# Attention stage of a language-model tower: paired embedding turns, the reciprocals' copy moved to VectorE, and rows centred and scaled on GpSimd

### What does this kernel compute?

```python
h = emb_weight[hash(x)] @ proj_weight.T * scale              # 64 x 128 x 256
z = layernorm(h)
q, k = split(z @ W_qk); v = z @ W_v                          # 8 heads, 64 (q, k) and 32 (v) wide
attn = softmax(q @ k.T * 64 ** -0.5 + conv[:, clipped_distance])
h = h + (attn @ v) @ W_out + b_out
h = h + ffn(layernorm(h))

def act_qdq(x):                                              # one scale for the whole tensor
    scale = max(max(abs(x)) / 32767, 1e-12)
    return clip(round(x / scale), -32768, 32767) * scale
def ffn(x):                                                  # w_* in blocks of 32 at 4 bits
    x = act_qdq(x)
    up, gate = act_qdq(x @ w_up.T), act_qdq(x @ w_gate.T)
    gate = act_qdq(gate * u16(sigmoid(gate)))
    return act_qdq(gate * up) @ w_down.T
```

### What was edited?

Raw rows of two sequences are turned together (two 128x128 turns a group in place of four 128x64), so that `eT` holds two sequences on the two halves of the partitions. The raw turns move from slot 0 to slot 1; the quadratic products move from slot 1 to slot 2 and into the banks of the probabilities, and VectorE multiplies them after the row maximum of slot 2. Value copies and key copies take two banks at once. The copy to `inv_T` goes from ScalarE to VectorE, the normalising of embedding rows from VectorE to GpSimd. Rows of `h2` are centred and scaled in place by GpSimd after their store, and one absolute maximum a group replaces the maximum and the minimum; the feed-forward scales with one number.

```diff
             def turn_raw(G, par):
 
                 wait(pe, gathered[par], gathered_count(G, par))
-                unit_ready(G - 2, RAW)
+                wait(pe, front_read, before(G - 2, RAW))
                 pe.sem_inc(raw_wait, 1)
-                for s in range(GS):
-                    last = pe.transpose(ps_f[0:ED, RAW % 2, s * P:(s + 1) * P], a["emb_rows"][:, par, s, :],
+                for k in range(GS // 2):
+                    last = pe.transpose(ps_f[:, 1, k * P:(k + 1) * P],
+                                        a["emb_rows"][:, par, 2 * k:2 * k + 2, :].rearrange("p u d -> p (u d)"),
                                         t["ident32"][:, :])
                 last.then_inc(front_done, 1)
 
-            def quadratic(G, q4):
+            def quadratic(G, q4, ps_z):
 
                 pe.wait_ge(front_read, before(G - 2, RAW) + 1)
                 wait(pe, z_times_e, G)
                 for s in range(GS):
-                    last = pe.matmul(ps_f[:, 1, s * ED:(s + 1) * ED], eT[:, q4, s * P:(s + 1) * P], a["c"][:, :],
-                                     start=True, stop=True)
+                    k = s // 2
+                    last = pe.matmul(ps_z[:, s % 2, k * ED:(k + 1) * ED], eT[half(s), q4, k * P:(k + 1) * P],
+                                     a["c"][half(s), :], start=True, stop=True)
                 last.then_inc(z_done, 1)
 
             def turn_normal(G):
 
                 pe.wait_ge(x_normed, G + 1)
-                if is_seq((G + 1) * GS):
-                    pe.wait_ge(z_times_e, G + 2)
-                unit_ready(G - 1, NORMAL)
+                if not (isinstance(G, int) and G == 0):
+                    pe.wait_ge(front_read, before(G - 1, V) + 1)
                 for s in range(GS):
-                    last = pe.transpose(ps_f[:, NORMAL % 2, s * P:(s + 1) * P],
...
                 if s == 0 and is_seq(g * GS):
-                    return [lambda: values(g, par), (lambda: turn_raw(g + 2, par)) if raw else None]
+                    return [lambda: values(g, par), None, None]
                 if s == 1 and nxt:
-                    return [(lambda: quadratic(g + 2, (q4 + 2) % 4)) if raw else None, lambda: turn_normal(g + 1)]
+                    return [None, None, lambda: turn_rows(g, par, raw)]
                 if s == 2 and nxt:
-                    return [lambda: keys(g + 1, 1 - par, K0), None]
+                    return [lambda: keys(g + 1, 1 - par, K0),
+                            (lambda: quadratic(g + 2, (q4 + 2) % 4, ps_p)) if raw else None, None]
                 if s == 3 and nxt:
-                    return [lambda: keys(g + 1, 1 - par, K2), None]
-                return [None] * 2
+                    return [lambda: keys(g + 1, 1 - par, K2), None, None]
+                return [None] * 3
+
+            def turn_rows(g, par, raw):
+                if raw:
+                    turn_raw(g + 2, par)
+                turn_normal(g + 1)
...
+                        pe.wait_ge(front_read, before(g, V) + 1)
                     pe.wait_ge(p_copied, n - 1)
+                    if front[1]:
+                        front[1]()
                     wait(pe, o_normed, n - 2)
                     mix(s % 2, par if s > 1 else 1 - par, (s - 2) % GS).then_inc(mixed, 1)
                 if is_seq(n - 3):
@@ -597,11 +603,13 @@
                         last = pe.matmul(ps_y[:, 0:DM], oT[:, (s + 1) % 2, k * P:(k + 1) * P], a["wo"][:, k, :],
                                          start=False, stop=k == DT - 1)
                     last.then_inc(projected, 1)
-                if front[1]:
-                    front[1]()
+                if front[2]:
+                    front[2]()
                 if is_seq(n - 1):
                     b = (s + 1) % 2
                     pe.wait_ge(exped, n)
+                    if s == 2 and is_seq((g + 2) * GS):
+                        pe.wait_ge(z_times_e, g + 3)
...
-                act.copy(eT[:, q4, :], ps_f[0:ED, RAW % 2, :]).then_inc(front_read, 1)
+                act.copy(eT[:, q4, :], ps_f[:, 1, 0:GT // 2]).then_inc(front_read, 1)
 
             def copy_normal(G, par):
                 unit(G - 1, NORMAL)
 
                 wait(act, scores, (G - 1) * GS)
-                act.copy(xT[:, par, :], ps_f[:, NORMAL % 2, :]).then_inc(front_read, 1)
+                act.copy(xT[:, par, :], ps_f[:, 0, :]).then_inc(front_read, 1)
 
             def copy_keys(G, par, k):
                 unit(G - 1, k)
-                act.copy(kT[:, par, k - K0, :], ps_f[:, k % 2, :]).then_inc(front_read, 1)
-
-            def copy_values(G, par, k):
-                if k == V0:
-
-                    wait(act, mixed, (G - 1) * GS)
-                unit(G, k)
-                pairs_of_v = v[:, par, :, :, :].rearrange("p (a u) h d -> p a u (h d)", u=2)
-                act.copy(pairs_of_v[:, :, k, :], ps_f[:, k, :].rearrange("p (a f) -> p a f", f=DM)).then_inc(front_read, 1)
+                pair = (k - K0) * 2
+                act.copy(kT[:, par, pair:pair + 2, :], ps_f[:, :, :]).then_inc(front_read, 1)
+
+            def copy_values(G, par):
+
+                wait(act, mixed, (G - 1) * GS)
+                unit(G, V)
+                act.copy(v[:, par, :, :, :].rearrange("p (a u) h d -> p u a (h d)", u=2),
+                         ps_f[:, :, :].rearrange("p u (a f) -> p u a f", f=DM)).then_inc(front_read, 1)
 
             def front_units(g, s, par, q4):
 
                 nxt, raw = is_seq((g + 1) * GS), is_seq((g + 2) * GS)
                 if s == 0 and is_seq(g * GS):
-                    return [lambda: copy_values(g, par, V0), lambda: copy_values(g, par, V1)] + (
-                        [lambda: copy_raw(g + 2, (q4 + 2) % 4)] if raw else [])
+                    return [lambda: copy_values(g, par)]
                 if s == 1 and nxt:
-                    return [lambda: copy_normal(g + 1, 1 - par)]
+                    return ([lambda: copy_raw(g + 2, (q4 + 2) % 4)] if raw else []) + [lambda: copy_normal(g + 1, 1 - par)]
                 if s == 2 and nxt:
-                    return [lambda: copy_keys(g + 1, 1 - par, K0), lambda: copy_keys(g + 1, 1 - par, K1)]
+                    return [lambda: copy_keys(g + 1, 1 - par, K0)]
                 if s == 3 and nxt:
-                    return [lambda: copy_keys(g + 1, 1 - par, K2), lambda: copy_keys(g + 1, 1 - par, K3)]
+                    return [lambda: copy_keys(g + 1, 1 - par, K2)]
                 return []
 
             def slot(g, s, q4):
@@ -716,10 +723,6 @@
                     act.wait_ge(p_turned, n)
                     wait(act, mixed, n - 2)
                     act.copy(pT[:, b, :, :].rearrange("p (u q) j -> p u (q j)", u=2), ps_p[:, :, :]).then_inc(p_copied, 1)
-                if is_seq(n - 2):
-                    act.wait_ge(inv_turned, n - 1)
-                    wait(act, o_normed, n - 2)
-                    act.copy(inv_T[:, :], ps_o[:, DT * P:2 * DT * P]).then_inc(inv_copied, 1)
...
+            def normalise(G, par):
+                pool.wait_ge(rstd_step, G * 3 + 3)
+
+                if not (isinstance(G, int) and G == 0):
+                    pool.wait_ge(front_done, before(G - 2, NORMAL) + 1)
+                pool.tensor_tensor(x_dup[:, :, :, :],
+                                   a["emb_rows"][:, par, :, :].unsqueeze(2).to_broadcast([P, GS, 2, ED]),
+                                   rs1[:, :].unsqueeze(2).unsqueeze(3).to_broadcast([P, GS, 2, ED]),
+                                   ALU.mult).then_inc(x_normed, 1)
...
+            def normalise_h2(G):
+
+                group = h2[:, bass.ts(G, GS), :]
+                mean = t["mean_var"][:, bass.ts(G, GS), 0].unsqueeze(2).to_broadcast([P, GS, DM])
+                rstd = t["rstd"][:, bass.ts(G, GS)].unsqueeze(2).to_broadcast([P, GS, DM])
+                pool.wait_ge(h2_saved, (G + 1) * 16)
+                pool.sem_inc(carried, 1)
+                pool.tensor_tensor(group, group, mean, ALU.subtract).then_inc(centred, 1)
+                pool.wait_ge(centred, G + 1)
+                pool.wait_ge(rstd2_step, G * 2 + 2)
+                pool.sem_inc(carried, 1)
+                pool.tensor_tensor(group, group, rstd, ALU.mult).then_inc(normalised2, 1)
+
             def slot(g, s, q4):
                 par = q4 % 2
                 n = g * GS + s
                 if s == 0 and is_seq(n + GS):
                     rstd_of_h(g + 1)
+                    normalise(g + 1, 1 - par)
                 if is_seq(n + 3 * GS):
 
                     if s == 1:
@@ -792,9 +819,11 @@
                         gather(1 - par, s)
                 if s == 3 and is_seq(n - 4):
                     rstd_of_h2(g - 1)
+                    normalise_h2(g - 1)
 
             def front0():
                 rstd_of_h(0)
+                normalise(0, 0)
...
-            def multiply_z(G, par):
+            def multiply_z(G, par, ps_z):
                 dve.wait_ge(z_done, G + 1)
                 wait(dve, var1_done, G)
```

(127 more changed lines are left out.)

18 lines of the change are left out of this document (7 added, 11 removed).

### What does the profiler show before the change?

How to read it: one execution, slowest core, us unless ns; L and a number is a source line. 1 busy time by engine, 2 the same in 40 slices (tenths; PEclk the granted TensorE clock), 3 DMA queues, 4 the chain that set the end, 5 groups by cost and what they waited for, 6 DMA issues and landing times.

```text
span 993.3 us, 17975 instructions
## 1 busy us (share of the span) xinstructions
PE 892.5 (90%) x5800; PEld 537.6 (54%) x5800; DVE 796.9 (80%) x1116; ACT 693.2 (70%) x1534; POOL 160.1 (16%) x203
## 2 busy tenths in 40 slices
PE   5779999998999999838999999999889999499998
PEld 4446666665666666513444444444334444388887
DVE  3758888887888888845777679999989999878884
ACT  2379999998999999812433368888879999433332
POOL 4322223332222210000000013333300000000000
PEclk9989999999999999978999999999999999799999
DMA  7000000000000010004666687888555666666672
GB/s 240 11 7 28 28 28 29 29 29 29 27 27 27 31 41 22 22 26 142 246 231 244 222 282 270 283 281 283 217 190 191 199 196 206 243 215 231 222 238 68
DMA packets 62134, 138.61 MB, mean 140 GB/s; under 512 B 22209, under 2 KB 33793, under 8 KB 61953
## 3 DMA queue, kind: packets, MB, share of 16 engines
q1 hardware_dynamic: 59600, 135.64, 39.8%
q0 software_dynamic: 2048, 2.10, 1.1%
q10 hardware_dynamic: 432, 0.22, 0.1%
HBM read 65.59 MB, written 68.16 MB: 135 GB/s over the span
## 4 chain that ended last, share of the span: by engine, by line
PE 32%; DMA 8%; ACT 5%; DVE 4%; issue 3%; POOL 2%; SPq 1%; DVEq 0%; ACTq 0%; POOLq 0%
PE ps_c L1539 19%; PE ps_c L1185 13%; DMA work<-gate_scratch 7%; POOL work L1279 2%; ACT work L1238 1%; ACT work L1241 1%; DVE big L1317 1%; ACT wgate_hl L1244 1%; SPq L1098 1%; DVE big L1342 0%; DVE xq_hl L1386 0%; DMA work<-level_scratch 0%; DMA work<-work 0%; DVE wgate_hl L1359 0%; DVE wgate_hl L1324 0%
## 5 line engine op out<-in xcount | busy, mean ns | idle before, releaser
L1539 PE MATMUL ps_c<-xq_hl,wup_hl 128*128 (+1 forms) x1152 | 256.2, 383 | 10.4 <-DVE amax L1312 6.3
L710 ACT ACTIVATE lg<-lg,row_max 128x128 f32<-128x128 f32 x512 | 198.2, 395 | 1.7 <-issue 1.7
L1539 PEld LDWEIGHTS ps_c<-xq_hl,wup_hl 128*128 128x128 f16 x1152 | 111.8, 98 | 153.8 <-DVE amax L1312 12.7
L1185 PE MATMUL ps_c<-wdown_hl,work 128*128 128x256 f16 x1152 | 127.5, 275 | 7.5 <-DVE work L1393 7.5
L1539 PE MATMUL ps_c<-xq_hl,wgate_hl 128*128 (+1 forms) x576 | 127.0, 385 | 7.0 <-DVE xq_hl L1297 7.0
L1185 PEld LDWEIGHTS ps_c<-wdown_hl,work 128*128 128x128 f16 x1152 | 113.4, 98 | 21.6 <-issue 7.8
L1207 ACT COPY big<-ps_c 128x1536 f32<-128x1536 f32 x32 | 46.0, 1439 | 102.3 <-PE ps_c L1539 102.3
L1251 ACT CAST work<-xq_hl 128x1536 f16<-128x1536 int16 x32 | 47.1, 1472 | 81.8 <-DVE xq_hl L1386 81.8
L710 ACT ACTIVATION_READ_ACCUMULATOR lg<-lg,row_max 128x1 f32 x512 | 99.2, 194 | 0.0
L1539 PEld LDWEIGHTS ps_c<-xq_hl,wgate_hl 128*128 128x128 f16 x576 | 56.9, 99 | 76.9 <-DVE xq_hl L1297 7.3
L1279 POOL TENSOR_SCALAR work<-work 128x1536 uint16<-128x1536 f32 x32 | 47.0, 1470 | 235.0 <-ACT work L1217 149.3
(11 more groups left out here) (180 smaller groups left out, 1406.4 us busy)
## 6 DMA issues: line engine op xcount, KB each, us to landing
gate_scratch<-big SPq DMA_DIRECT2D x32, 768.0 KB, 3.3
work<-gate_scratch SPq DMA_DIRECT2D x32, 768.0 KB, 4.4
level_scratch<-work SPq DMA_DIRECT2D x32, 384.0 KB, 2.6
work<-level_scratch SPq DMA_DIRECT2D x32, 384.0 KB, 3.4
qu_scratch<-work SPq DMA_DIRECT2D x32, 384.0 KB, 2.5
xq_hl<-qu_scratch SPq DMA_DIRECT2D x16, 768.0 KB, 5.8
h_scratch<-big SPq DMA_DIRECT2D x16, 512.0 KB, 2.6
xq_hl<-h_scratch SPq DMA_DIRECT2D x16, 512.0 KB, 6.6
```

What stands on the lines that cost most here:

```text
L710: last = act.activation(lg[:, b, q, :], lg[:, b, q, :], ACT.Exp, bias=row_max[:, b, q:q + 1], accum_out=sums[:, b, q:q + 1])
L1185: last = pe.matmul(ps_c[b % 2][:, s // 2, s % 2 * DM:(s % 2 + 1) * DM], o_hl[:, b % 2, xh, k * GT + s * P:k * GT + (s + 1) * P], t["wdown" ...
L1539: last = pe.matmul(ps[:, f, :], w[:, wh, k, cols], xq[:, xh, k, tok], start=i == 0, stop=i == len(terms) - 1)
```

### What were the times without the change?

| | |
|---|---|
| time, median of 3 | 998.34 us (995.56 to 999.87) |
| profiled execution: its time, its span | 995.07 us, 993.3 us |
| busy over the span: TensorE, VectorE, ScalarE, GpSimd | 90%, 80%, 70%, 16% |
| busy in the stretch 300 to 360 us (attention), of 60 us: TensorE, VectorE, ScalarE, GpSimd | 56.39, 49.56, 55.66, 15.99 us |
| granted TensorE clock in that stretch | 1.00 |
| VectorE, mean of one: scores plus bias, row maximum, `oT` | 1215, 1210, 423 ns |
| VectorE's row maximum in a third slot, by the timeline | 252.21 to 253.43 us |
| ScalarE, mean of one: probabilities' copy (two banks) | 1012 ns |
| GpSimd, mean of one: 128x1536 TENSOR_SCALAR of the feed-forward | 1470 ns |
| store of one group of `h2` (512 KB), median from issue to landing | 2.6 us |

### Faster or slower?

New time over old: 0.9773, so faster.

The changed kernel takes 974.75 us (median of 4 runs, 973.9 to 976.21) against 997.62 us of the kernel before beside it (median of 4, 995.56 to 999.87): ratio 0.9773, 95% interval 0.975 to 0.9796, 22.9 us less. The profiled execution took 975.29 us, its span is 973.5 us; that is 19.8 us less than the profiled execution of before, which was the shortest of its runs.

What follows compares the result with a forecast made beforehand. The prediction took the attention stage to be bound by a loop between ScalarE and TensorE, not by either engine's total. Its terms, -17 - 16 + 19 + 2.5, gave about -12 us: 986 us, range 974 to 996.

Steps and rivals of the forecast that it cites:

- Reciprocals' copy: Attention loop: moving this copy off ScalarE saves 0.26 us in each of 64 slots, 17 us.
- Raw turns held behind the value copies: First slot of each group: raw turns one slot later and one value copy save 1.0 us in 16 groups, 16 us.
- The third slot: Third slot of each group: probabilities' turns wait for VectorE's multiplication of the quadratic product, 1.2 us a group, 19 us given back.
- The end of attention: Last group: waits for its store, two GpSimd passes over 1024 elements and the maximum, an estimated 4 us more.
- the scale chain: After attention: a shorter scale chain takes 1.5 us off the added 4 us.
- The feared other side: Attention slots: GpSimd's passes stretch VectorE, which sets slots at 1 us more each group; near 1014 us; chance of slower 0.11.

### Why the prediction of about 12 us less was right in its direction and half the size

**What made the kernel faster** is shown by undoing it: with the reciprocals' copy put back on ScalarE the kernel took 986.69 us, with the raw embedding turns put back into the first slot of each group 989.84 us, with both 1002.09 us, against 974.75 us with neither (995 to 998 us before the change). In ratios to the kernel before, the two parts are worth 12.7 and 15.3 us, and together 28.2. They took work out of a loop that ScalarE and TensorE run once a sequence: eight exponentials, the turns of the probabilities, their copy. In the rows, slots went from 5.54 to 5.28 us by the first part, and the first slot of a group from 6.52 to 6.25 by the first alone and on to 5.28 with the second. What the first part alone brings was also measured directly: the kernel before with only that copy moved to VectorE took 986.95 us, 10.3 us less, with none of GpSimd's new work.

**Reciprocals' copy, forecast 17 us: right in its price by slot, for too many slots.** I took 0.26 us from each of 64 slots, since that copy held the next exponential back by that much. Ordinary slots went from 5.54 to 5.28 us. Undone in the changed kernel it cost 12.7 us, since third slots, which TensorE's own work keeps at 5.69 us, did not feel it; in the profiles up to 2.8 us of that is the stall told below. Tried alone on the kernel before it gave 10.3 us, since second slots there were full of TensorE's work. No run shows the full 17 us from this part alone.

**Raw turns held behind the value copies, forecast 16 us: right, for three groups too many.** I put 1.0 us on 16 groups. The first slots became 18.5 us shorter in all: 4.2 us of that is the reciprocals' copy (16 times 0.26), 12.5 us the hold, which only 13 groups have, and 1.8 us a single stall of ScalarE (below). With the turns put back the loss was 15.3 us.

**The third slot, forecast to give back 19 us: this is the step that failed.** I reckoned 1.2 us a group, because the quadratic product moves there and the next turns of the probabilities must wait until VectorE, after its row maximum, has multiplied it. The wait for that product is there, but it is far smaller than I made it, and it is not alone: TensorE's own work, with the product's passes in that slot, ends at almost the same time. The third slots took 91.63 us in 16 groups, 7.2 us above 16 ordinary ones of 5.28 (13 of the groups have the product). A usual third slot, from the timeline of the kernel after:

```profile
318.65 1.19 DVE L894 TENSOR_REDUCE x_peak<-big 128x4 f32<-128x1024 f32 x1
...
318.92 1.13 PE L581 MATMUL ps_scores<-kT,xT 64*128 64x512 f32 x4
...
322.24 1.13 PE L603 MATMUL ps_y<-wo,oT 128*128 128x256 f32 x4
...
322.93 0.41 DVE L837 TENSOR_TENSOR z_e<-ps_probs,emb_rows 128x256 f32<-128x256 f32 x1
...
323.44 1.06 PE L615 MATMUL ps_probs<-ident,lg 128*128 128x128 f32 x8
324.54 1.01 ACT L725 COPY pT<-ps_probs 128x1024 f32<-128x1024 f32 x1 [0.74 <-PE ps_probs L615]
```

The turns at 323.44 have no idle time ahead: TensorE came to them out of its own work, which ended at 323.37, just as the product was ready, at 323.34. Over all slots the wait of these turns for the product sums to little (waits of TensorE in the kernel after, 57 to 398 us: us in total, times, longest):

```profile
PE ps_probs L615 <- ACT lg L717: 10.3, 20, 2.3
PE ps_probs L615 <- DVE z_e L837: 1.4, 4, 0.4
```

With the reciprocals' copy put back on ScalarE, VectorE had 0.41 us less to do in each slot, and the third slots still took 5.69 us and at most 5.74: TensorE's work alone makes them almost as long.

What I missed is that VectorE comes into the third slot early. I had taken its row maximum in a third slot of before and put the new work on top. But that work, the multiplication and the sum after it, 0.41 us each, left VectorE's second slot. There its addition of the bias had begun 0.42 us after that slot's turns (248.08 against 247.66 us); now it begins 0.26 us ahead of them (317.42 against 317.68). So the maximum over the rows of `h2`, which comes next, ended 0.92 us after the start of the third slot's scores in the rows above, and 1.26 us after it in a longer third slot, in place of 1.82 us. The timeline of the kernel before:

```profile
248.90 1.13 PE L577 MATMUL ps_scores<-kT,xT 64*128 64x512 f32 x4
...
249.50 1.22 DVE L875 TENSOR_REDUCE h_bottom<-big  x1
```

And TensorE's part of the lengthening is short: two sequences on two halves of the rows let the eight passes of the quadratic product finish in 0.56 us (in the first group, at 60.28 us), where one half took 1.00 us before (at 244.24 us). The Trainium skill, in TensorEngine Tiling (Array Packing), Tiling Modes, lists two tiles of 64 rows by 128 columns; these two numbers agree with two such tiles working side by side.

**The end of attention, forecast +4 us, and the scale chain, -1.5: right.** The stage grew by 5.24 us and the chain shrank by 1.83. The end of attention before, by the timeline:

```profile
435.67 1.21 DVE L875 TENSOR_REDUCE h_bottom<-big 128x4 f32<-128x1024 f32 x1
440.94 0.23 DVE L1447 TENSOR_TENSOR x_tok<-h_top,mean_var 128x64 f32<-128x64 f32 x1 [4.06 <-PEq L374]
```

The end of attention after, by the timeline:

```profile
410.66 1.89 POOL L800 TENSOR_TENSOR big<-big,mean_var 128x1024 f32<-128x1024 f32 x1 [0.51 <-DMA h_scratch<-big]
412.76 1.89 POOL L804 TENSOR_TENSOR big<-big,rstd 128x1024 f32<-128x1024 f32 x1 [0.20 <-POOL big L800]
...
414.68 1.22 DVE L894 TENSOR_REDUCE x_peak<-big 128x4 f32<-128x1024 f32 x1 [5.90 <-POOL big L804]
419.60 0.22 DVE L1455 TENSOR_REDUCE x_mx<-x_peak 128x1 f32<-128x64 f32 x1 [3.69 <-PEq L373]
```

VectorE idles 5.90 us for the store and two GpSimd passes of 1.89 us, work that in all other groups lies beside the loop. Another 0.9 us of the growth is none of this: TensorE, after 2.10 us without work, made the last projection in 2.07 us at a granted clock of 0.50 (1.2 GHz), where before it took 1.13 us at 1.00 (2.4 GHz) after 1.65 us without work.

**Left out of the sum: the start, -3.47 us, in part luck.** The first probabilities' turns come 3.47 us sooner. The rows show shorter pieces on the preparing chain, where each waits for the last: the second quadratic product there takes 1.12 us in place of 1.97, the raw turns ahead of it 0.69 in place of 1.06. These two are 1.2 us. The first scores start 2.87 us sooner in the two profiles, but kernels with the same code up to there differ by up to 1.9 us, and the means of four new and two old kernels by 1.2 us. Which part of the change brings how much was not tried.

**The sum.** For the attention slots I forecast 14 us less and the profiles show 23.1; for the end of attention and the scale chain 2.5 us more, measured 3.4; the start's 3.5 us I did not count. The rest of the feed-forward took 3.4 us more, which I did not count either. The medians differ by 22.9 us, the two profiled executions by 19.8. The 12 us too much for the third slot make up the error; the measured 974.75 us lies only 0.75 us inside the fast end of my range (974 to 996).

**The feared other side, GpSimd stretching VectorE to 1014 us: it exists, off the path.** I gave VectorE some 2 us of spare time a group; in the stretch 300 to 360 us of the kernel before it idled 10.4 us of 60, about 4 us a group. One kind of VectorE instruction is stretched (below), and the slots in which that happens stay at 5.28 us.

### What carries over to other kernels?

Where two engines hand one buffer back and forth, read the loop from the timeline, from one start of the same instruction to the next, and price a change by what it takes out of that loop: a copy of 0.38 us that delayed the next turn of the loop by 0.26 us was worth 0.26 us in each slot that this loop set (not in those that TensorE's own work filled), though VectorE, busy for 80% of the span, had to make it instead. In-order queues make position a cost of its own: two short turns placed ahead of the loop's work, waiting for a copy, cost 1.2 us a group, and no time that shows in the slot one later, whose median is 5.30 us. For what a change adds, ask which of several limits ends last in that slot, each worked out from that slot's own instructions, and take out of the slot ahead what has left it; I put VectorE's new work on top of where it had stood in the old order, and overpriced it by 12 us.

### What was not expected of the hardware?

In these rows a GpSimd pass over two SBUF inputs holds a short copy on VectorE until the pass ends. Timeline of the kernel after, fourth slot:

```profile
240.77 1.90 POOL L800 TENSOR_TENSOR big<-big,mean_var  x1
...
242.02 0.80 DVE L876 COPY inv_wide<-inv_sum 128x256 f32<-128x256 f32 x1
...
242.93 1.89 POOL L804 TENSOR_TENSOR big<-big,rstd  x1 [0.27 <-POOL big L800]
```

The copy, 0.28 us alone, takes 0.80 us and ends 0.15 us after the pass. Of 44 such copies between 100 and 340 us, 19 took over 0.4 us, up to 1.29; before, none of 41 did. Of the 19, 17 end 0.14 or 0.15 us after a GpSimd pass over two SBUF inputs; the other two (0.49 us) meet none. The row maximum that ran in the middle of the same pass took its usual 1.22 us. The Trainium skill, in the GPSIMD Engine Reference, Specifications, says that GpSimd's SBUF interfaces are shared with VectorE and that contention comes with VectorE instructions in a two-port mode or with two SBUF inputs. The rows agree in that the one-input maximum isn't hit. The copy has one input too, and no run here shows whether it ran in a two-port mode.

ScalarE has one stall a run with no releaser, in the middle of the attention stage, in some kernels. It is the first exponential of a slot, in the kernel before and in the one with the reciprocals' copy back on ScalarE:

```profile
237.86 0.40 ACT L710 ACTIVATE lg<-lg,row_max 128x128 f32<-128x128 f32 x1 [1.73 <-issue]
```

```profile
229.90 0.40 ACT L717 ACTIVATE lg<-lg,row_max 128x128 f32<-128x128 f32 x1 [1.80 <-issue]
```

The changed kernel and the one with only the raw turns back have no such stall, and no first slot out of line. The kernel before with the copy alone on VectorE has one too (1.62 us), so it does not hang on that copy alone, and so has the one with both parts undone (1.69 us). In the profiles about 1.8 us of the gain is this stall's absence. With the copy put back on ScalarE its return makes one first slot 1.9 us longer than the others and the second slot after it 0.9 us. Whether the executions without a profile have it is not known, nor why it comes and goes. The first slot of a group that was read before the change, at 240.95 us, is the one with this stall: the 2.66 us that TensorE idles there ahead of the raw turns are 0.81 us a group later (at 264.85 us).
